# Two elementwise steps of each pair unit are moved from GpSimd to VectorE

**Trace summary.** The page is one execution under the profiler, slowest core; times in us unless marked ns, Lnnn a source line. Parts: engine busy times, 40 slices in busy tenths (PEclk is TensorE's granted clock), DMA queues, the critical chain, the costliest instruction groups (busy, mean ns, idle before and its releaser), DMA issues.

```text
span 1146.6 us, 14187 instructions
## 1 busy us (share of the span) xinstructions
PE 995.1 (87%) x5306; PEld 481.6 (42%) x5306; DVE 805.4 (70%) x1704; ACT 424.7 (37%) x633; POOL 196.7 (17%) x173
## 2 busy tenths in 40 slices
PE   5999799985999896989999999899898988676095
PEld 3334345432444342434444445344444443334075
DVE  6787999479921997677577665468577777855936
ACT  5573201010000100456664463156564544564130
POOL 2352000000000332113121221022131211321000
PEclk7899999997999998999999999999999998565569
DMA  6484513402024240404040212231040100004900
GB/s 210 167 232 148 150 37 110 110 1 74 1 74 92 85 122 10 115 1 115 1 91 25 46 70 46 70 65 51 1 115 1 40 3 1 6 1 187 398 1 20
DMA packets 88196, 88.70 MB, mean 77 GB/s; under 512 B 76672, under 2 KB 76864, under 8 KB 81984
## 3 DMA queue, kind: packets, MB, share of 16 engines
q1 hardware_dynamic: 86080, 85.70, 25.6%
q0 software_dynamic: 2048, 2.10, 0.7%
HBM read 53.71 MB, written 18.35 MB: 63 GB/s over the span
## 4 chain that ended last, share of the span: by engine, by line
PE 59%; DVE 24%; issue 9%; ACT 3%; DMA 2%; POOL 2%; DVEq 0%; SPq 0%; ACTq 0%; POOLq 0%
PE psum L1234 12%; PE psum L1235 12%; PE psum L1236 12%; DVE xaug L829 3%; PE psum L1433 2%; PE psum L1283 2%; PE psum L1430 2%; PE psum L1282 2%; DMA arena<-xw_scratch,idx 2%; DVE sm L684 2%; DVE vals L858 2%; DVE idx L865 2%; DVE arena L792 2%; POOL arena L467 1%; PE psum L1263 1%
## 5 line engine op out<-in xcount | busy, mean ns | idle before, releaser
L1234 PE MATMUL psum<-Rhi,arena 128*128 128x512 f16 x960 | 369.7, 385 | 39.1 <-DVE arena L786 39.1
L1235 PE MATMUL psum<-Rlo,arena 128*128 128x512 f16 x960 | 369.3, 385 | 0.0
L1236 PE MATMUL psum<-Rhi,arena 128*128 128x512 f16 x960 | 368.5, 384 | 0.0
L1234 PEld LDWEIGHTS psum<-Rhi,arena 128*128 128x128 f16 x960 | 94.9, 99 | 157.9 <-issue 32.6
L1236 PEld LDWEIGHTS psum<-Rhi,arena 128*128 128x128 f16 x960 | 95.1, 99 | 116.7 <-issue 6.1
L1235 PEld LDWEIGHTS psum<-Rlo,arena 128*128 128x128 f16 x960 | 95.0, 99 | 112.0 <-issue 14.0
L467 POOL DMA_INDIRECT arena<-xw_scratch,idx x64 | 63.5, 993 | 349.8 <-DVE idx L865 303.3
L472 POOL TENSOR_TENSOR arena<-arena 128x512 f32<-128x512 f32 (+3 forms) x40 | 46.4, 1159 | 221.6 <-DVE arena L1028 221.6
L476 POOL TENSOR_TENSOR arena<-arena 128x512 f32<-128x512 f32 (+3 forms) x40 | 45.3, 1133 | 220.1 <-ACT arena L603 220.0
L497 ACT ACTIVATE sm<-sm 128x1 f32<-128x1 f32 (+4 forms) x24 | 4.9, 206 | 199.1 <-DVEq L667 199.1
L829 DVE CUSTOM_DVE_ANT_0 xaug<-Rhi,arena 128x2048 bf16<-128x2048 f16 x32 | 73.2, 2288 | 4.8 <-ACT arena L504 4.0
(11 more groups left out here) (263 smaller groups left out, 1588.4 us busy)
## 6 DMA issues: line engine op xcount, KB each, us to landing
arena<-in_adj_dram SPq DMA_DIRECT2D x32, 1024.0 KB, 6.4
rt_scratch<-arena SPq DMA_DIRECT2D x16, 1024.0 KB, 8.7
Rhi<-rt_scratch SPq DMA_DIRECT2D x16, 512.0 KB, 14.4
Rlo<-rt_scratch SPq DMA_DIRECT2D x16, 512.0 KB, 14.9
arena<-xw_scratch,idx POOLq DMA_INDIRECT x64, 3.5
arena<-in_x_dram SPq DMA_DIRECT2D x1, 512.0 KB, 4.3
xb_scratch<-arena SPq DMA_DIRECT2D x1, 512.0 KB, 3.9
xw_scratch<-arena SPq DMA_DIRECT2D x1, 512.0 KB, 7.9
```

What stands on the lines that cost most here:

```text
L1234: mm(o[:, :], hi, Rhi[:, k, cs], start=(k == 0), stop=False)
L1235: mm(o[:, :], hi, Rlo[:, k, cs], start=False, stop=False)
L1236: ins = mm(o[:, :], lo, Rhi[:, k, cs], start=False, stop=(k == NB - 1))
```

**Starting point.**

| | before |
|---|---|
| median of three runs | 1151.11 us |
| the profiled execution's own time | 1148.53 us |
| its span | 1146.6 us |
| TensorE busy | 995.1 us (87%) |
| VectorE busy | 805.4 us (70%) |
| ScalarE busy | 424.7 us (37%) |
| GpSimd busy | 196.7 us (17%) |
| the chain that ended last, by engine | TensorE 59%, VectorE 24%, issue 9%, ScalarE 3%, DMA 2%, GpSimd 2% |

**Reference program.**

```python
def artanh(x):
    x = jnp.clip(x, -1 + 1e-07, 1 - 1e-07)
    return 0.5 * (jnp.log1p(x) - jnp.log1p(-x))

def logmap(p1, p2, c):
    sub = mobius_add(-p1, p2, c)
    sub_norm = _norm(sub)
    lam = lambda_x(p1, c)
    sqrt_c = jnp.sqrt(c)
    return 2.0 / sqrt_c / lam * artanh(sqrt_c * sub_norm) * sub / sub_norm
...
# L2
x_t = logmap0(x, c)
left = x_t @ w_att[:D, 0]
right = x_t @ w_att[D:, 0]
adj_att = jax.nn.sigmoid(left[:, None] + right[None, :] + b_att[0]) * adj
x_local = logmap(x[:, None, :], x[None, :, :], c)
support_t = jnp.einsum('ij,ijd->id', adj_att, x_local)
return proj(expmap(x, support_t, c), c)
...
x = _layernorm(x + _L1_gnn_ref(x, adj, ...))   # needs A @ A, the top 4 of each row, a gather
x = _layernorm(x + _L2_gnn_ref(x, adj, ...))
```

**Modification.** VectorE does `total(n)` right behind `ratio(n)`, and `difference(n)` right ahead of `pair_factor(n)`'s multiply, each with a wait on a semaphore for its operand. The two functions of GpSimd and their calls go; GpSimd's loop holds only the gathers. The whole diff:

```diff
--- before.py
+++ after.py
@@ -467,22 +467,10 @@
                     nc.gpsimd.indirect_dma_start(gath[:, t, :], None, xw_dram,
                                                  bass.IndirectOffsetOnAxis(idx[:, (k - 1) % 2, t:t + 1], 0)).then_inc(gathered, 16)
 
-            def total(n):
-                pool.wait_ge(ratio_ready, n + 1)
-                nc.gpsimd.tensor_tensor(dn(n), dn(n), cd(n), ALU.add).then_inc(total_ready, 1)
-
-            def difference(n):
-                pool.wait_ge(artanh_ready, n + 1)
-                nc.gpsimd.tensor_tensor(cd(n), cd(n), z(n), ALU.subtract).then_inc(diff_ready, 1)
-
             pool.wait_ge(xw_stored, 16)
             for m in top_order[0:7]:
                 gather(m)
             for t in range(FIRST_SLOT, END_SLOT):
-                if piece(t, 3) is not None:
-                    difference(piece(t, 3))
-                if piece(t, 1) is not None:
-                    total(piece(t, 1))
                 if t % 16 == 2 and t // 16 - 1 < NB:
                     gather(t // 16 - 1)
 
@@ -1026,12 +1014,16 @@
                 if n >= 3:
                     dve.wait_ge(sum_done, weighed_before[n - 2])
                 v.tensor_tensor(z(n), cd(n), dn(n), ALU.subtract).then_inc(ratio_ready, 1)
+                dve.wait_ge(ratio_ready, n + 1)
+                v.tensor_tensor(dn(n), dn(n), cd(n), ALU.add).then_inc(total_ready, 1)
 
             def clip(n):
                 dve.wait_ge(root_ready, n + 1)
                 v.tensor_scalar(z(n), z(n), T_MAX, None, ALU.min).then_inc(clipped_ready, 1)
 
             def pair_factor(n):
+                dve.wait_ge(artanh_ready, n + 1)
+                v.tensor_tensor(cd(n), cd(n), z(n), ALU.subtract).then_inc(diff_ready, 1)
                 dve.wait_ge(diff_ready, n + 1)
                 v.tensor_tensor(cd(n), cd(n), dn(n), ALU.mult).then_inc(factor_ready, 1)
```

**After the run.** The kernel needs nearly the same time, 0.28% less.

Ten runs of each kernel: before 1150.74 us median (1148.51 to 1152.32), after 1147.66 us median (1144.88 to 1150.18). The ratio is 0.9972, 95% interval 0.9959 to 0.9986. In a later comparison the ratio was 0.9965 (0.9947 to 0.9983). The change makes the kernel 3 to 4 us faster.

The account below looks back on a forecast made before the run. TensorE was taken to bound the stage beside the square, and the last units' hand-overs the end after it. The terms gave 1151.1 - 2.8 - 2 + 1 = about 1147.3 us, range 1139 to 1154 us.

Parts of the forecast that it names:

- TensorE sets the pace while the square runs: Stage beside the square: TensorE busy 102.64 of 110 us, VectorE 75.78; slack should hide most of the change's cost or saving.
- Artanh to multiply gets 0.7 us shorter: From artanh's third activation to the multiply: 1.37 us over GpSimd becomes about 0.65 us on VectorE, 0.7 us less.
- Four units in lockstep at the end: Last row block, after the square: four units each save 0.7 us on the dependent path, 2.8 us together.
- Another 2 us around the last node terms and from gathers that no longer queue: Units around the last node terms, and gathers no longer queued behind GpSimd's arithmetic: another 2 us saved.
- VectorE's work and waiting grow by 12 us over the 40 units: VectorE's occupation per unit: 1.20 - 0.74 - 0.16 = 0.3 us more, 12 us over 40 units, nearly all in TensorE's shadow.
- The added work: VectorE in each unit: two more operations of about 0.60 us each, 1.20 us a unit.
- the lost wait for GpSimd: VectorE in each unit: its wait on GpSimd goes, 24.4 us over 33 units or 0.74 us each.
- The relief: VectorE's clip beside GpSimd's sum: 644 ns against 486 ns of a like instruction, so 0.16 us a unit back.
- The 1 us put against the gain: Places where VectorE is late with node terms, does not wait for GpSimd and carries 1.2 us more per unit: 1 us lost.
- The strongest way to a slower kernel: Around each block's node terms VectorE, not TensorE, is late; the 12 us land whole: 1163 us; chance of slower 0.18.
- the sum's move: The sum behind the ratio, moved to VectorE, runs beside ScalarE's root and should cost nothing on the dependent path.

**Why the prediction was right in time and wrong in places.**

The main cause of the measured 3 us is the shorter way from artanh's last activation on ScalarE to the multiply on VectorE: 1.37 us by way of GpSimd before, 0.76 us after. With the difference alone moved, the kernel took 0.9985 and, in a second comparison, 0.9983 of the time before (both intervals end below 1), about 1.8 us. That move also takes some of GpSimd's arithmetic from beside VectorE; releasing GpSimd earlier keeps the two apart. With nothing moved and GpSimd merely released 0.52 us earlier, the kernel took 0.9986, with an interval up to 1.0007; with the sum on VectorE, the same earlier release made 0.9980 (up to 0.9994) out of 0.9998. Neither step is clear of noise by itself. Taken together, by an estimate from their intervals, the earlier release is worth 0.0016, give or take 0.0014: about 1.8 us, with 0.2 to 3.4 us possible. The medians alone show less, 0.65 us with nothing moved.

VectorE's relief from GpSimd's arithmetic is the rival. With the sum alone moved, the clip got its whole relief and the ratio was 0.9998: nothing. But the neighbour can cost time: with the whole change and idle multiplies on GpSimd at both old places, the hand-over stayed at 0.76 us and the kernel took 1.0043. With the whole change and the signal sent over GpSimd again, it took 1.0095; that is more than the old hand-over explains, since the kernel before had the same 1.38 us, and here VectorE's work and waiting had grown by 16 us. Between the difference alone (0.9985, 0.9983) and the whole change (0.9972, 0.9965) lies another 1 to 2 us. The intervals overlap, and idle multiplies on GpSimd at the sum's old place only (0.9981) settled nothing, since they left the clip at 413 ns where it had been 644. Where that rest comes from is open.

Point by point:

- *TensorE sets the pace while the square runs, so the change shows after it.* Held as far as the traces show: the units beside the square took 491.4 us before and 491.6 after. A second profile of after had 489.3, so a part of the gain in this stage is neither shown nor excluded. The cover is thin: with the multiply's signal sent over GpSimd, 0.66 us more waiting in every unit, that stage took 495.7 us.
- *Artanh to multiply gets 0.7 us shorter, 1.37 to 0.65.* Nearly right; it measured 0.61 us less, 1.37 to 0.76.
- *Four units in lockstep at the end give 4 x 0.7 = 2.8 us.* This is the term that was mis-sized. From the end of the node terms to the last sum the stage went from 52.8 to 52.0 us, in a second profile 51.5: 0.8 to 1.3 us. The hand-overs do not add up: counted from the end of the node terms, the four multiplies start 0.6, 0.5, 0.7 and 1.3 us sooner than before, not 0.6, 1.2, 1.9 and 2.5. The second to last unit shows where a lead is lost. TensorE's timeline and ScalarE's read of its distance, first the kernel before:

```profile
1021.16 0.37 PE L1378 MATMUL psum<-arena 64*128 64x512 f16 x1 [2.64 <-ACT arena L612]
...
1022.49 0.69 ACT L587 ACTIVATE arena<-psum,cols 128x512 f32<-128x512 f32 x1 [0.18 <-PE psum L1381]
```

  and then the kernel after:

```profile
1020.78 0.58 PE L1370 MATMUL psum<-arena 64*128 64x512 f16 x1 [2.33 <-ACT arena L600]
...
1022.90 0.69 ACT L575 ACTIVATE arena<-psum,cols 128x512 f32<-128x512 f32 x1 [0.97 <-PE psum L1373]
```

  The node terms end within 0.3 us of each other in the two traces. The distance starts 0.38 us sooner after the change, but its first matmul takes 0.58 us instead of 0.37, and ScalarE reads it 0.41 us later than before: the lead became a wait of 0.97 us for TensorE. TensorE's granted clock from 1020 to 1023 us was 0.86 before and 0.50, the lower of its two levels (1.2 GHz), after. Whether the change has a part in that, or only the chance of one execution, is not shown.
- *Another 2 us around the last node terms and from gathers that no longer queue.* From the square's end to the end of the node terms 40.8 us became 39.2, so the size is near. But the kernels with half of the change, with the earlier signal or with idle work at the sum's place only had 39.4 to 39.8 there, so it isn't a mark of the whole change, and one profile of before can't price it. Gathers that no longer queue are not the reason. The last gather's first issue on GpSimd and the addition of its rows on VectorE, first the kernel before:

```profile
976.15 0.97 POOL L467 DMA_INDIRECT arena<-xw_scratch,idx  x1
...
984.75 2.05 DVE L880 SCALAR_TENSOR_TENSOR xaug<-arena,wts,xaug 128x64 f32<-128x64 f32 x4
```

  and then the kernel after:

```profile
973.15 1.40 POOL L467 DMA_INDIRECT arena<-xw_scratch,idx  x1 [56.63 <-DVE idx L853]
...
985.29 1.24 DVE L868 SCALAR_TENSOR_TENSOR xaug<-arena,wts,xaug 128x64 f32<-128x64 f32 x4
```

  Before, the gather went out 2.95 us behind the end of the search for the top 4, right after GpSimd's sum; after, 0.27 us behind it. Yet VectorE had no idle time ahead of the addition in either trace: that queue stood off the path. What got shorter is the addition, which before ran beside GpSimd's next sum (984.32 to 985.76).
- *VectorE's work and waiting grow by 12 us over the 40 units.* Wrong in sign: they fell by 3.9 us, from 427.4 to 423.5. The added work was right (48 us), and so was the lost wait for GpSimd (33.3 us against 30), but 6.5 us of waiting for ScalarE took its place. The relief was taken as 0.16 us a unit for the clip, 6 us; the clip gave 11.4 us, since the group that it was compared with had been slowed too, and all instructions together gave 25 us. The 1 us put against the gain, for a VectorE that is late around node terms, does not show in any row: that stage got shorter.
- *The strongest way to a slower kernel, VectorE late around the node terms.* It did not come, because that growth wasn't there. But VectorE being busier does cost time: when the idle multiplies were put on GpSimd at both places, which made VectorE's busy time 9 us longer, the kernel took 1.0043 of the time before.

The predicted 1147.3 us and the measured 1147.66 us agree, but the way there was part luck: the lockstep term came out 1.5 to 2 us too large, the 1 us against it did not show, and the sum's move was taken at nothing, while its share is open.

**What to carry to other kernels.**

Price a helper engine by the way over it, from the producer's end to the consumer's start, and not by its busy share: GpSimd was 17% busy and made the multiply wait 33 us in all. A release that stands behind an instruction whose result the receiver doesn't read is a delay for nothing; moving the signal ahead of it costs one semaphore, and brought here about what moving the difference alone brought (0.9986 and 0.9985, the first with an interval that reaches 1). And when a load leaves a neighbouring engine, look at the consumer's other instructions as well: half of the 48 us of work that VectorE took over came back as shorter instructions, and the part of it that came with the sum alone bought no time that showed (0.9998).

**What the runs showed of the hardware.**

GpSimd's arithmetic stretches VectorE's instructions unevenly: the one-input clip took 0.93 us beside it and 0.42 us without, one two-input multiply 1.69 us and 0.68 us.

After 34.8 us without work, TensorE starts at the lower clock level (granted clock 0.50 from 1090.0 to 1094.5 us of the kernel after), and whether the higher level comes while its next matmuls run differs from execution to execution. The same 32 matmuls of the last stage, in the timeline of the kernel before

```profile
1095.07 5.10 PE L1480 MATMUL psum<-blT,arena 64*128 64x64 f32 x32 [0.68 <-ACT arena L647]
```

of the kernel after

```profile
1094.81 7.09 PE L1472 MATMUL psum<-blT,arena 64*128 64x64 f32 x32 [0.67 <-ACT arena L635]
```

and of the kernel with idle work at the sum's place

```profile
1088.10 3.97 PE L1479 MATMUL psum<-blT,arena 64*128 64x64 f32 x32 [0.67 <-ACT arena L642]
```

took 5.10, 7.09 and 3.97 us, at a granted clock of 0.73, 0.50 and 0.93; in the 6 to 7 us behind them it was 0.50 in all three. The time from the last sum to the end was 92.6, 95.0 and 91.4 us, and 94.8 to 95.4 us in the other eight profiles. No instruction of the change stands there. Such a step of 2 to 4 us is as large as the whole gain. With the first unit starting 1.7 us sooner in the profile of before, it is why that one has the shorter span, although its stages between are 2.2 us longer.
